# Transposing the attention probabilities by DMA instead of on TensorE

### What does this kernel compute?

```python
q, k, v = (einsum('bsi,oi->bso', layernorm(x), W) for W in (Wq, Wk, Wv))
q, k = rope(q), rope(k)
kw, vw = concat(previous window, own window)      # 1024 keys
scores = einsum('bhnid,bhnjd->bhnij', q, kw) * HD ** -0.5
mask = (j > i) & (j <= i + 512)                   # 512 keys for each query
attn = softmax(where(mask, scores, -inf))
x = x + einsum('bsi,oi->bso', merge_heads(attn @ vw), Wo)
x = x + W1 @ gelu(W0 @ layernorm(x) + b0) + b1    # 2048 -> 8192 -> 2048
```

### What does the change do?

TensorE's four transposes of a step and ScalarE's copy of their result are gone. In their place SyncE issues one transposing DMA per step, from pb straight into pt, on the queue that also carries the rope swaps. The triangles of a group come 16 quarters after the key of its last transpose instead of 2, and PV 3 quarters after them instead of 4; the key of a transpose is 4 quarters after its scores instead of 6. P has six buffers instead of four and transposed P three instead of two; the new buffers lie where the tiles of the first norm were, so a few waits keep them apart, and the second norm's first four tiles move to other addresses.

```diff
 S_KEY = [44 + (7 * s) // 2 + max(0, 16 - s // 4) for s in range(NSTEP)]
-T_KEY = [k + 6 for k in S_KEY]
-G_KEY = [T_KEY[4 * g + 3] + 2 for g in range(NGRP)]
-V_KEY = [k + 4 for k in G_KEY]
+T_KEY = [k + 4 for k in S_KEY]
+G_KEY = [T_KEY[4 * g + 3] + 16 for g in range(NGRP)]
+V_KEY = [k + 3 for k in G_KEY]
 PAIR_LAST = [i for i in range(NPROJ) if item(i)[2] != "v" and item(i)[3] == 1]
 R_KEY = [4 * i + 10 for i in PAIR_LAST]
...
 T_O = table((g, k + 2) for g, k in enumerate(V_KEY))
...
-    pb = [at(f"pb{j}", [128, 512], F16, 169984 + 1024 * j) for j in range(4)]
-    pt = [at(f"pt{j}", [128, 2048], F16, 174080 + 4096 * j) for j in range(2)]
+    pb = [at(f"pb{j}", [128, 512], F16, o) for j, o in enumerate(
+        (169984, 171008, 172032, 173056, 208896, 209920))]
+    pt = [at(f"pt{j}", [128, 2048], F16, o)
+          for j, o in enumerate((174080, 178176, 204800))]
     ptb = [at(f"ptb{j}", [128, 512], F16, 182272 + 1024 * j) for j in range(2)]
     ost = [at(f"ost{j}", [128, 512], F16, 184320 + 1024 * j) for j in range(4)]
     eb = [at(f"er{j}", [128, 1024], F16, 190464 + 2048 * j) for j in range(3)]
     es = [at(f"es{j}", [128, 1024], F16, 196608 + 2048 * j) for j in range(3)]
     lnb = [at(f"lnb{j}", [128, D], F16, 202752 + 4096 * j) for j in range(2)]
+    lna = [at(f"lna{j}", [128, D], F16, 196608 + 4096 * j) for j in range(2)]

     wo = [at(f"wo{c}", [128, 8192], F16, 16384 * c) for c in range(4)]
...
             tn.matmul(dg_part(s), q, kr[b][:, k0:k0 + 128],
                       start=True, stop=True).then_inc(fs["sS"], 1)

-        def pe_ptrans(tn, s):
-            tn.wait_ge(fs["sNorm"], s + 1)
-            if s >= 1:
-                tn.wait_ge(fs["sPTc"], s)
-            ins = None
-            for j in range(4):
-                c = (s % 2) * 512 + j * 128
-                ins = tn.transpose(ptr[1][:, c:c + 128],
-                                   pb[s % 4][:, j * 128:(j + 1) * 128], idh[:])
-            ins.then_inc(fs["sT"], 1)
-
         def pe_pv(tn, g):
             u, b, h, _ = step(4 * g)
             tn.wait_ge(fs["sG"], 2 * g + 2)
...
+                        p = pt[g % 3][:, qc * 512 + j * 128:
                                       qc * 512 + (j + 1) * 128]
...

         def act_exp(sc, s):
             sc.wait_ge(fs["sMax"], s + 1)
-            if s >= 4:
-                sc.wait_ge(fs["sT"], s - 3)
+            if s == 4:
+                sc.wait_ge(fs["sTr"], 2 * NT0)
+            if s >= 6:
+                sc.wait_ge(sPT[s % 6], 16 * (s // 6))
             j = s % 4
-            sc.activation(pb[j][:], sc_bank(s), AF.Exp,
+            sc.activation(pb[s % 6][:], sc_bank(s), AF.Exp,
                           bias=nmax[:, j:j + 1], accum_out=sums[:, j:j + 1]
                           ).then_inc(fs["sExp"], 1)
-
-        def act_ptcopy(sc, s):
-            g, qc = divmod(s, 4)
-            sc.wait_ge(fs["sT"], s + 1)
-            if qc == 0 and g >= 2:
-                sc.wait_ge(fs["sPV"], g - 1)
-            sc.copy(pt[g % 2][:, qc * 512:(qc + 1) * 512],
-                    ptr[1][:, (s % 2) * 512:(s % 2) * 512 + 512]
-                    ).then_inc(fs["sPTc"], 1)

         def act_out(sc, g):
             sc.wait_ge(fs["sPV"], g + 1)
...
+        def l2_src(t):
+            return (lna if t < 4 else lnb)[t % 2]
+
         def act_norm2(sc, t):
             act_rstd(sc, NT0 + t)
             if t >= 2:
                 sc.wait_ge(sLs[t % 2], 16 * (t // 2))
-            sc.activation(lnb[t % 2][:], yb[t % 4][:], AF.Identity,
+            if t == 0:
+                sc.wait_ge(fs["sRope"], NPAIR)
+            if t == 4:
+                sc.wait_ge(fs["sPV"], NGRP)
+                sc.wait_ge(sLs[1], 32)
+            sc.activation(l2_src(t)[:], yb[t % 4][:], AF.Identity,
                           scale=rstd[:, t % 2:t % 2 + 1],
                           bias=nmr[:, t % 2:t % 2 + 1]).then_inc(fs["sLn"], 1)
...
-            v.tensor_scalar(pb[j][:], pb[j][:], rec[:, j:j + 1], None,
+            v.tensor_scalar(pb[s % 6][:], pb[s % 6][:], rec[:, j:j + 1], None,
                             OP.mult).then_inc(fs["sNorm"], 1)

...
         def dve_tri(v, g):
-            v.wait_ge(fs["sPTc"], 4 * g + 4)
-            src = pt[g % 2][:, :].rearrange("p (q c) -> p q c", q=4)[:, :, 0:128]
+            for qc in range(4):
+                s = 4 * g + qc
+                v.wait_ge(sPT[s % 6], 16 * (s // 6 + 1))
+            src = pt[g % 3][:, :].rearrange("p (q c) -> p q c", q=4)[:, :, 0:128]
             dst = ptb[g % 2][:, :].rearrange("p (q c) -> p q c", q=4)
...
                         ).then_inc(sSw[r % 3], 16)
+
+        def sp_ptrans(sp, s):
+            g, qc = divmod(s, 4)
+            sp.wait_ge(fs["sNorm"], s + 1)
+            if s == 8:
+                sp.wait_ge(fs["sTr"], 2 * NT0)
+            if qc == 0 and g >= 3:
+                sp.wait_ge(fs["sPV"], g - 2)
+            sp.dma_start_transpose(
+                pt[g % 3][:, qc * 512:(qc + 1) * 512].rearrange(
+                    "p (j c) -> p j c", j=4),
+                pb[s % 6][:]).then_inc(sPT[s % 6], 16)

         def sp_ostore(s, g):
...
             s.wait_ge(fs["sLn"], NT0 + t + 1)
-            s.dma_start(l2_sp[t * 128:(t + 1) * 128, :], lnb[t % 2][:]
+            s.dma_start(l2_sp[t * 128:(t + 1) * 128, :], l2_src(t)[:]
                         ).then_inc(sLs[t % 2], 16)
...
                         sp_swap(s, r)
+                    for st in T_T.get(q, ()):
+                        sp_ptrans(s, st)
                     for g in T_OST.get(q, ()):
...
-                    for s in T_T.get(q, ()):
-                        pe_ptrans(tn, s)
...
-                    for s in T_C.get(q, ()):
-                        act_ptcopy(sc, s)
```

More of the change, by code:

```diff
@@ L102 @@
 T_N = table((s, k + 3) for s, k in enumerate(S_KEY))
-T_C = table((s, k + 1) for s, k in enumerate(T_KEY))
 T_O = table((g, k + 2) for g, k in enumerate(V_KEY))
@@ L272, in build_nc @@
             "sTe0", "sTe1", "sItem", "sEv", "sRm", "sRope", "sS", "sPc",
-            "sMax", "sExp", "sNorm", "sT", "sPTc", "sG", "sPV", "sO", "sYe",
+            "sMax", "sExp", "sNorm", "sG", "sPV", "sO", "sYe",
             "sL2T", "sXeD", "sXeA", "sXt", "sB0", "sW0S", "sF1P", "sF1E",
@@ L280, in sems @@
                     for j in range(n)]
+        sPT = sems("sPT", 6)
         sX, sXp = sems("sX", 3), sems("sXp", 3)
@@ L435, in pe_pv @@
                     if j < 4:
-                        p = pt[g % 2][:, qc * 512 + j * 128:
+                        p = pt[g % 3][:, qc * 512 + j * 128:
                                       qc * 512 + (j + 1) * 128]
```

### What does the profiler show before the change?

How to read it: one execution, slowest core, us unless ns; L and a number is a source line. 1 busy time by engine, 2 the same in 40 slices (tenths; PEclk the granted TensorE clock), 3 DMA queues, 4 the chain that set the end, 5 groups by cost and what they waited for, 6 DMA issues and landing times.

```text
span 2999.6 us, 47881 instructions; the slowest of 8 cores (2969.4 to 2999.6 us)
## 1 busy us (share of the span) xinstructions
PE 2841.1 (95%) x16704; PEld 1501.4 (50%) x16704; DVE 1662.2 (55%) x3339; ACT 847.2 (28%) x1558; POOL 212.4 (7%) x285
## 2 busy tenths in 40 slices
PE   4899999999999999989999999999799997599998
PEld 3566666666666654434444444444344443244443
DVE  5655555555555564546665656666445554445555
ACT  5655544544445442223222222222000000000000
POOL 1110000000000000000000000000130000131000
PEclk9999999999999999999999999999899998799999
DMA  8461313313132557677677777786876678956676
GB/s 233 130 107 32 71 29 70 70 31 70 29 70 64 120 172 247 214 207 172 159 164 179 166 163 165 179 183 165 226 222 196 196 216 245 223 169 190 198 213 217
DMA packets 123405, 462.80 MB, mean 154 GB/s; under 512 B 12196, under 2 KB 53156, under 8 KB 99748
## 3 DMA queue, kind: packets, MB, share of 16 engines
q0 software_dynamic: 37904, 166.74, 29.8%
q1 hardware_dynamic: 76692, 259.44, 25.7%
q10 hardware_dynamic: 8576, 33.56, 4.0%
HBM read 472.27 MB, written 109.05 MB: 194 GB/s over the span
## 4 chain that ended last, share of the span: by engine, by line
PE 87%; DMA 8%; issue 2%; DVE 1%; ACT 1%; SPq 0%; DVEq 0%; POOL 0%; ACTq 0%; POOLq 0%
PE pk L784 25%; PE pk L824 23%; PE pk L356 16%; PE pk L348 9%; PE pk L378 7%; DMA aq<-g_sp 4%; PE pk L440 2%; PE ptr L418 2%; PE pk L401 1%; DMA w1s<-w_l 1%; DMA l2b<-l_sp 1%; DMA xb<-x_ctx 1%; PE pk L404 1%; DMA g_sp<-gst 1%; DMA es<-er 1%
## 5 line engine op out<-in xcount | busy, mean ns | idle before, releaser
L824 PE MATMUL pk<-w1s,aq 128*128 128x512 f16 x3584 | 794.8, 385 | 81.1 <-DMA aq<-g_sp 56.8
L824 PEld LDWEIGHTS pk<-w1s,aq 128*128 128x128 f16 x3584 | 353.2, 99 | 522.6 <-issue 114.7
L784 PE MATMUL pk<-xop,w0r 128*128 128x512 f16 x2048 | 475.1, 380 | 0.0
L969 DVE TENSOR_TENSOR eb<-eb,pk 128x512 f32<-128x512 f32 x396 | 271.4, 687 | 301.8 <-PE pk L824 301.7
L784 PE MATMUL pk<-xop,w0s 128*128 128x512 f16 x1536 | 364.5, 380 | 3.7 <-DVE w0s L890 3.3
L784 PEld LDWEIGHTS pk<-xop,w0r 128*128 128x128 f16 x2048 | 200.5, 98 | 240.8 <-issue 1.9
L499 ACT ACTIVATE pb<-pk,sm 128x512 f16<-128x512 f32 x256 | 176.0, 687 | 273.2 <-DVE sm L584 271.0
L784 PEld LDWEIGHTS pk<-xop,w0s 128*128 128x128 f16 x1536 | 150.4, 98 | 187.6 <-issue 8.7
L378 PE MATMUL pk<-wo,oT 128*128 128x512 f16 x1024 | 229.2, 381 | 4.8 <-DVE yb L612 4.8
L584 DVE TENSOR_REDUCE sm<-pk 128x1 f32<-128x512 f32 x256 | 177.2, 692 | 27.4 <-DVE pk L579 1.4
L508 ACT COPY pt<-ptr 128x512 f16<-128x512 f16 x256 | 149.7, 585 | 84.5 <-PE ptr L418 84.1
(11 more groups left out here) (95 smaller groups left out, 3056.3 us busy)
## 6 DMA issues: line engine op xcount, KB each, us to landing
aq<-g_sp SPq DMA_DIRECT2D x50, 1792.0 KB, 9.0
w0r<-w_l POOLq DMA_DIRECT2D x64, 1024.0 KB, 12.1
g_sp<-gst SPq DMA_DIRECT2D x64, 896.0 KB, 5.3
w1s<-w_l POOLq DMA_DIRECT2D x76, 512.0 KB, 12.4
es<-er SPq DMA_DIRECT2D x144, 128.0 KB, 2.3
xb<-x_ctx POOLq DMA_DIRECT2D x17, 1024.0 KB, 6.8
yb<-x_ctx SPq DMA_DIRECT2D x16, 1024.0 KB, 7.1
y_sp<-yb SPq DMA_DIRECT2D x16, 1024.0 KB, 10.2
```

The source lines that it names most:

```text
L784: ins = tn.matmul(bank(u, which), lhs[:, k, :], xblk(tp, rhs_blk)[:, k * 512:(k + 1) * 512], start=(first and k == 0), stop=(k == 7), skip ...
L824: ins = tn.matmul(bank(u, which), aq[u % 2][:, c:c + 128], w1blk(p0 + k, bblk), start=(first and k == 0), stop=(k == nk - 1), skip_group_c ...
L969: v.tensor_add(c, c, bank(u, bk)).then_inc(fs["sF2E"], 1)
```

### How long did it take before?

| | before |
|---|---|
| median of the runs | 3015.74 us (3013.63 to 3236.79) |
| the profiled execution, slowest core | 3001.11 us |
| its span in the trace | 2999.6 us |
| spans of the eight cores | 2969.4 to 2999.6 us |
| TensorE busy | 2841.1 us (95%) |
| VectorE busy | 1662.2 us (55%) |
| ScalarE busy | 847.2 us (28%) |
| GpSimd busy | 212.4 us (7%) |
| chain that ended last | TensorE 87%, DMA 8%, issue 2%, VectorE 1%, ScalarE 1% |
| SyncE's queue (q1) | 76692 packets, 259.44 MB |

### What was expected?

The prediction took TensorE to bound the attention from start to end. From 3015.7 us it took 59 us for the transposes and added 6 us for swaps behind transposes, giving 2963 us, with a range of 2947 to 3070 us.

### Did it help?

Slower: a run takes 0.72% more time than it did.

| | before | after |
|---|---|---|
| median of the runs | 3014.68 us (3004.62 to 3236.79) | 3081.44 us (3026.14 to 3476.38) |
| ratio after / before | | 1.0072 (95% interval 1.0041 to 1.0102) |
| the profiled execution, slowest core | 3001.11 us | 3033.97 us |
| its span in the trace | 2999.6 us | 3032.1 us |
| spans of the eight cores | 2969.4 to 2999.6 us | 2971.2 to 3032.1 us |

The change made the kernel 0.7% slower.

A forecast was written before the change was run, and what follows sets the result against it.

The forecast's parts named there:

- The start: In the attention TensorE is busy 599.38 of 600 us, so what leaves its list leaves the time.
- The term of 59 us: In the attention, four transposes taken from TensorE in each of 256 steps, 0.23 us per step, save 59 us.
- the term of 6 us: On SyncE's queue, swaps behind transposes and in-order waits for P make VectorE's waits reach TensorE, losing 6 us.
- the queue's pace: On SyncE's queue, a transpose costing about a swap's 2.3 us keeps up with a step every 3.87 us.
- The row of a 9.01 us swap in the chain: In the chain of waits, 16 quarters, about 18 us, cover even a DMA as late as this 9.01 us one.
- A transpose was taken to cost what a swap costs: On SyncE's queue, one 128 KB transposing DMA per step costs about a 128 KB swap's 2.3 us.
- The rival of the prediction: In the steps, 4.6 us per transpose adds 186 us, ending near 3202 us; slower by over 2% had chance 0.24.

### Why was the prediction wrong?

The main cause: the rope swaps stand behind the transposing DMAs on SyncE's queue, and while weights are loaded a transpose takes that queue for many microseconds. VectorE waits for the swaps (90.1 us on the profiled core, 16.2 us before), TensorE for VectorE's merge of the diagonal blocks (40.7 to 71.5 us by core, at most 1.1 before), and TensorE runs at the lower clock level behind each long wait. With nothing changed but the queue of the swaps, ScalarE's instead of SyncE's, the kernel took 2964.67 us in the one execution that counts on all cores, against 3030.7 us with all on SyncE's queue and 3007.2 us before the change; on cores 0 to 3 alone, over five to ten executions, it was 2977.0, 3023.1 and 3003.8 us.

- The start was right: TensorE bounds the attention, and taking 256 groups of four transposes from it is worth time. The term of 59 us (0.23 us each) was about right or somewhat large. With the queue conflict gone Wo begins 39 to 49 us earlier on cores 4 to 7 (1026.6 to 1033.5 us for 1070.0 to 1075.5), and 6.5 to 17.8 us of waits for the merge remain there, 45 to 63 us together on a core. The whole kernel gains 27 us (cores 0 to 3) to 42.5 us (2964.67 for 3007.2). That this lies near the 2963 us forecast doesn't bear the forecast out: it needed another queue for the swaps.
- The step that failed is the term of 6 us for the swaps behind the transposes and for SyncE's waiting in order. The mechanism was named, but its size was wrong, and the prediction gives no working for it: it measured 66 us (3030.7 - 2964.67), or 46 us by cores 0 to 3 (3023.1 - 2977.0). What the prediction says of the queue's pace goes by the swap's median landing, 2.3 us, which the change left at 2.3 us. The loss is in the ten or so worst swaps: beside five of the weight loads they landed after 12.9 to 16.5 us instead of 6.9 to 9.5, though they were issued as promptly as before. The row of a 9.01 us swap in the chain was read as something that 16 quarters would cover, the 18 us that the change puts between a group's last transpose and its triangles. They cover the transposes, for which the product of P and V waits 2.6 us in all. The swap has its own slack, five quarters from its issue to VectorE's multiplication, about 5.5 us by the same 1.1 us for a quarter, and the 9 us swap before the change had already used it up: VectorE's longest wait for a swap was 3.2 us on that core.
- A transpose was taken to cost what a swap costs. In the median it nearly does: 2.4 us to landing. It is 544 packets to the plain copy's 144, and SyncE takes 1.2 us to issue it instead of 0.5. With plain copies of the same 128 KB in its place, which leave P untransposed, the wait for the merge fell to 0.7 to 9.3 us, and the slowest of cores 4 to 7 to 0.987 of the kernel before. The Trainium skill (Advanced Engine Details and Errata, "X-Bar Transpose (TRN2)") says that transposing DMAs are as fast as regular ones. The medians over the whole kernel come near to that, 2.4 and 2.0 us; a weight load doesn't bear it out, as the transposes there landed after 10.7 us in the median and plain copies after 7.0 us, and the worst transpose landed after 15.5 to 37.2 us by core, the worst copy after 13.5 to 17.0 us.
- The burst of loads has its part too: with the twelve weight loads of six of the eight units spread out, and swaps and transposes still on one queue, the long waits inside the units were gone (3.4 to 8.7 us in all on four cores) and only the one beside Wo's weights stayed on the others, up to 29.7 us.
- The rival of the prediction, a queue that takes 4.6 us for each transpose and so sets the pace of all steps, didn't happen: half the transposes landed within 2.4 us, and a step comes every 3.87 us. The kernel ended on the slower side by another way, a few long stalls.
- Why the changed kernel is not merely even: added to the kernel before, with TensorE's transposes kept, the transposing DMAs put Wo's start back by 46 to 58 us and left the length of Wo at 246 us. That is about the saving, so up to Wo the changed kernel is nearly level (Wo begins at 1072.4 to 1089.6 us, 2 to 18 us later than before). Its further loss lies in Wo, which lasts 249 to 278 us by core instead of 246 to 248. There the last swap meets the loads of Wo's last weights and of the first outputs, which on the profiled core of the changed kernel go out together at 1062 us, after a wait for the stores of the later PV, where before they went out at 1046 to 1049 us. That the later PV is what brings them together is read from the traces and wasn't tried alone. Their meeting costs little without the transposes: with plain copies in their place the same loads also went out together, at 1003 to 1018 us, and Wo lasted 250 us on cores 4 to 7.

The Trainium skill (DMA: Bandwidth & Descriptors, "Queues, rings and completion order") says that SyncE and ScalarE each own one ring on each of the same 16 DMA engines and that descriptors are consumed in ring order. The runs agree: in the weight loads inside the units, swaps behind transposes landed after 12.9 to 16.5 us, and on ScalarE's queue, with the same packets in all, after 7.5 to 10.2 us, though both were issued 0.1 us after their source was written. So there the order on the queue made them late and not SyncE's issuing. At Wo's weights both did: the swap was issued 13.0 us late, behind one transpose that took SyncE 12.30 us, and then landed after 17.1 us.

### What carries over to other kernels?

Before moving work to a DMA queue, list what already goes through it with somebody waiting, and compare the worst landings of those transfers, in the busiest stretch, with the slack of their waiter; the median on the page said nothing of it here. In this kernel the transfers that an in-order engine waits for did better on another queue than the stream of many small packets, and the loads did better spread than in a burst. Here the long stalls of TensorE also cost clock, so the waits were dearer than their sum.

### What did the runs show of the hardware?

- A transposing DMA of a 128x512 f16 tile from SBUF to SBUF is 544 packets, all under 512 bytes, and 1.2 us of SyncE's time; a plain DMA of the tile is 144 packets and 0.5 us. The median landings are 2.4 and 2.0 us.
- While other loads kept the DMA engines busy, issuing one transpose held SyncE for up to 14.7 us (12.3 us on the profiled core, 21.6 us when the changed kernel was run again); it held back everything behind it in SyncE's list.
- In such a load (DMA engines busy 0.97 of the time) a 128 KB swap behind transposes on its queue landed after 12.9 to 16.5 us, and on another queue beside the same transposes after 7.5 to 10.2 us.
- After 6.26 us of waiting TensorE ran eight 512-column matmuls in 3.57 us instead of 1.9 us, and was back at the full level by 610 us (mean granted clock 0.66 from 600 to 610 us, 1.00 from 610 to 620 us).
